# Node phase of a graph layer: gate and output bias folded into the weights, reciprocal square roots in pairs, one statistics instruction for two rows

### Which function is being tuned?

```python
def _layernorm(x, axis=-1, eps=1e-05):
    m = jnp.mean(x, axis=axis, keepdims=True)
    v = jnp.var(x, axis=axis, keepdims=True)
    return (x - m) / jnp.sqrt(v + eps)
...
    # second layer, on x1 = _layernorm(x + first layer)
    m = x @ W_n2m.T
    ...
    out = out.reshape(n, D_MSG)              # zero for a node without an edge
    x_r = m @ Wskip.T + bskip
    beta = jax.nn.sigmoid(jnp.concatenate([out, x_r, out - x_r], axis=-1) @ Wbeta.T)
    out = beta * x_r + (1.0 - beta) * out
    return out @ W_m2n.T
...
    x = _layernorm(x + _L0_gnn_ref(...), axis=-1)
    x = _layernorm(x + _L1_gnn_ref(...), axis=-1)
```

### Which lines change?

- Setup: VectorE no longer splits the node bias into three bfloat16 rows, and they are no longer moved by DMA. TensorE computes the mean of each column of w_node with the bias row, and VectorE adds it, so that each column sums to its bias. ScalarE's copy of the transposed rows adds 1.0, so that the product with the new weights holds the bias. The bias matmul of each row of the chunk is gone.
- First statistics: one instruction reads two rows interleaved (512 elements, neighbours 256 elements apart) and leaves mean and sum of squared deviations of each row, so the aggregation instructions and the copy ahead of them are gone; the factor 1/D moves into the addition of epsilon.
- Powers: the two power instructions of a chunk step (first norm of chunk c, second norm of chunk c-4) are one instruction over 8 values for each partition.
- Final scaling: GpSimd scales two rows instead of three, ScalarE two instead of one, both with the power itself; VectorE's separate product for ScalarE's row is gone. The squares go to a scratch buffer instead of the output buffer, and the store is issued one step earlier.

The diff, without the tile declarations and counters of the setup stage and the names of semaphores:

```diff
...
@@ -338,9 +341,11 @@
                                            f_tp[0:rows, b, a, :], flip[0:rows, P - rows:P])
                 for a in range(2):
                     for b, (t0, rows) in enumerate(blocks):
-                        last = t.transpose(banks[:, 4, a * 256 + t0:a * 256 + t0 + rows],
-                                           f_dir[0:rows, b, a, :], ident[0:rows, 0:rows])
-                done(last)
+                        t.transpose(banks[:, 4, a * 256 + t0:a * 256 + t0 + rows],
+                                    f_dir[0:rows, b, a, :], ident[0:rows, 0:rows])
+                for k in range(KD):
+                    t.matmul(banks[:, 7, 0:D + 1], mean_m[:], w_node[:, k, :], start=k == 0, stop=False)
+                done(t.matmul(banks[:, 7, 0:D + 1], mean_1[:], brow[:, 1, :], start=False, stop=True))
 
                 pe.wait_ge(dve_step, 6)
                 t.matmul(banks[:, 5, 0:T], flip[:], rt[:, 1, :], start=True, stop=True)
...
@@ -396,7 +401,7 @@
                 link(v.tensor_copy(w_e[0:R, 0:M], banks[0:R, 5, 0:P]))
                 link(v.tensor_copy(w_e[0:R, M:2 * M], banks[0:R, 5, 0:P]))
 
-                for i in range(2):
+                for i in range(1):
                     link(v.tensor_copy(bsplit[:, i, 0, :], brow[:, i, :]))
                     link(v.tensor_tensor(bres[:, i, :], brow[:, i, :], bsplit[:, i, 0, :], ALU.subtract))
                     link(v.tensor_copy(bsplit[:, i, 1, :], bres[:, i, :]))
@@ -417,6 +422,8 @@
                     link(v.tensor_copy(w_node[:, k, :], banks[:, k, 0:D + 1]))
                 dve.sem_inc(dve_step, 1)
                 dve.wait_ge(pe_step, 7)
+                for k in range(KD):
+                    link(v.tensor_tensor(w_node[:, k, :], w_node[:, k, :], banks[:, 7, 0:D + 1], ALU.add))
                 for a in range(4):
                     link(v.tensor_copy(pt[:, a, :], banks[:, a // 2, (a % 2) * 256:(a % 2) * 256 + T]))
                     link(v.tensor_copy(rt[:, a, :], banks[:, 2 + a // 2, (a % 2) * 256:(a % 2) * 256 + T]))
@@ -443,13 +450,12 @@
             @block.scalar
             def _(act):
                 act.wait_ge(dve_step, 5)
-                for i, t in enumerate((b_qx, b_node)):
-                    act.dma_start(t[:], bsplit[0:1, i, :, :]).then_inc(wr, 16)
+                act.dma_start(b_qx[:], bsplit[0:1, 0, :, :]).then_inc(wr, 16)
                 act.wait_ge(dve_step, 7)
                 for k in range(3):
                     for b, (t0, rows) in enumerate(blocks):
                         act.dma_start(maskd[k, t0:t0 + rows, :], mrow[0:rows, k, b, :]).then_inc(tables_stored, 16)
-                act.wait_ge(wr, 16 * 2)
+                act.wait_ge(wr, 16)
 
         def spread(ap, axis, shape):
 
...
@@ -507,16 +513,13 @@
             x2 = SS("node_x2", [P, U, G, D])
             xo = SS("node_out", [P, U, G, D])
             spare = SS("node_spare", [P, 1])
-            st = SS("node_stats", [P, 2, G, 6])
-            mv = SS("node_mean_var", [P, 2, G, 2])
-            var1 = SS("node_var1", [P, 2, G])
-            rstd1 = SS("node_rstd1", [P, 2, G])
+            st = SS("node_stats", [P, 2, G, 3])
+            var = SS("node_var", [P, 2, 2, G])
+            rstd = SS("node_rstd", [P, 2, 2, G])
             beta = SS("node_beta", [P, 2, G])
             ssq = SS("node_ssq", [P, 2, G])
-            var2 = SS("node_var2", [P, 2, G])
-            rstd2 = SS("node_rstd2", [P, 2, G])
-            last_factor = SS("node_scale", [P, 2, 1])
-            power = SS("node_power", [P, G])
+            squared = SS("node_squared", [P, G, D])
+            power = SS("node_power", [P, 2, G])
 
 
             rows = SS("m_rows", [P, G, D])
...
@@ -572,7 +575,7 @@
                     sem_wait(sp, gathered, c, k=16 * G)
                     sp.dma_start(chunk_of(xrows_c, c), rows[:].rearrange("p j d -> p (j d)")).then_inc(rows_stored, 16)
 
-                pipeline(sp, NGA, (load, 0), (store, 7), m=CH, slow=[(keep, 4)])
+                pipeline(sp, NGA, (load, 0), (store, 6), m=CH, slow=[(keep, 4)])
                 sp.wait_ge(rows_stored, 16 * CH)
                 for s in range(U):
                     sp.wait_ge(out_stored[s], 16 * len(range(s, NGA, U)))
@@ -583,29 +586,24 @@
 
                 def stats(c, slot, turn):
                     dve.wait_ge(x_in[slot], 16 * (turn + 1))
-                    for j in range(G):
-                        last = v.bn_stats(st[:, slot % 2, j, :], xin[:, slot, j, :])
+                    sem_wait(dve, x1_ready, c, back=2)
+                    for j in range(0, G, 2):
+                        last = v.bn_stats(st[:, slot % 2, j:j + 2, :].rearrange("p j s -> p (j s)"),
+                                          xin[:, slot, j:j + 2, :].rearrange("p j d -> p d j"))
                     last.then_inc(bn_done, 1)
 
                 def normalise(c, slot, turn):
-                    sem_wait(dve, rstd1_ready, c)
+                    sem_wait(dve, rstd_ready, c)
                     sem_wait(dve, x2_b, c, back=U)
                     for j in range(G):
-                        last = v.tensor_scalar(x1[:, slot, j, :], xin[:, slot, j, :], mv[:, slot % 2, j, 0:1],
-                                               rstd1[:, slot % 2, j:j + 1], ALU.subtract, ALU.mult)
+                        last = v.tensor_scalar(x1[:, slot, j, :], xin[:, slot, j, :], st[:, slot % 2, j, 1:2],
+                                               rstd[:, slot % 2, 0, j:j + 1], ALU.subtract, ALU.mult)
                     last.then_inc(x1_ready, 1)
 
-                def aggregate(c, slot, turn):
-                    h = slot % 2
+                def variance_1(c, slot, turn):
                     sem_wait(dve, bn_done, c)
-                    v.tensor_copy(spare[:], st[:, h, 0, 1:2])
-                    for j in range(G):
-                        last = v.bn_aggr(mv[:, h, j, :], st[:, h, j, :])
-                    last.then_inc(mv_ready, 1)
-
-                def variance_1(c, slot, turn):
-                    sem_wait(dve, mv_ready, c)
-                    v.tensor_scalar(var1[:, slot % 2, :], mv[:, slot % 2, :, 1], EPS, None, ALU.add).then_inc(var1_ready, 1)
+                    sem_wait(dve, rstd_ready, c, back=2)
+                    v.tensor_scalar(var[:, slot % 2, 0, :], st[:, slot % 2, :, 2], 1.0 / D, EPS, ALU.mult, ALU.add).then_inc(var1_ready, 1)
 
                 def residual(c, slot, turn, half):
 
@@ -628,15 +626,8 @@
                 def variance_2(c, slot, turn):
 
                     sem_wait(dve, ssq_ready, c, k=G)
-                    sem_wait(dve, rstd2_ready, c, back=2)
-                    v.tensor_scalar(var2[:, slot % 2, :], ssq[:, slot % 2, :], D * EPS, None, ALU.add).then_inc(var2_ready, 1)
-
-                def last_scale(c, slot, turn):
-
-                    sem_wait(dve, rstd2_ready, c)
-                    sem_wait(dve, last_ready, c, back=2)
-                    v.tensor_scalar(last_factor[:, slot % 2, :], rstd2[:, slot % 2, G - 1:G], float(D) ** 0.5, None, ALU.mult
-                                    ).then_inc(scale_ready, 1)
+                    sem_wait(dve, rstd_ready, c, back=2 - LATE)
+                    v.tensor_scalar(var[:, slot % 2, 1, :], ssq[:, slot % 2, :], 1.0 / D, EPS, ALU.mult, ALU.add).then_inc(var2_ready, 1)
 
                 def indices(c):
                     sem_wait(dve, gathered, c, k=16 * G, back=1)
@@ -659,7 +650,8 @@
                     sem_wait(dve, taken, c, k=2)
                     v.tensor_tensor(msgs[:, part(c), :], fd[:], rd[:], ALU.add).then_inc(msgs_ready, 1)
 
-                pipeline(dve, NGA, (stats, 0), (residual_a, 3), (last_scale, 5), (aggregate, 0), (variance_2, 4),
+                dve.wait_ge(power_set, 2)
+                pipeline(dve, NGA, (stats, 0), (residual_a, 3), (variance_2, LATE),
                          (normalise, 1), (variance_1, 0), (residual_b, 3), m=CH, slow=[(indices, 0), (places, 1), (combine, 5), (add_up, 6)])
                 dve.wait_ge(msgs_ready, CH)
                 n = [0]
@@ -680,24 +672,27 @@
             def _(pool):
                 g = nc.gpsimd
                 g.memset(power[:], -0.5).then_inc(power_set, 1)
-                pool.wait_ge(power_set, 1)
-
-                def rstd_1(c, slot, turn):
-                    sem_wait(pool, var1_ready, c)
-                    g.tensor_tensor(rstd1[:, slot % 2, :], var1[:, slot % 2, :], power[:], ALU.pow).then_inc(rstd1_ready, 1)
-
-                def rstd_2(c, slot, turn):
-                    sem_wait(pool, var2_ready, c)
-                    g.tensor_tensor(rstd2[:, slot % 2, :], var2[:, slot % 2, :], power[:], ALU.pow).then_inc(rstd2_ready, 1)
+                g.memset(var[:], 1.0).then_inc(power_set, 1)
+                pool.wait_ge(power_set, 2)
+
+                def rstds(c, slot, turn):
+
+                    if not (isinstance(c, int) and c >= NGA):
+                        sem_wait(pool, var1_ready, c)
```

(50 more changed lines are left out.)

### Where does the old version spend its time?

How to read it: one execution, slowest core, us unless ns; L and a number is a source line. 1 busy time by engine, 2 the same in 40 slices (tenths; PEclk the granted TensorE clock), 3 DMA queues, 4 the chain that set the end, 5 groups by cost and what they waited for, 6 DMA issues and landing times. The chain is left out here.

```text
span 3082.6 us, 57151 instructions
## 1 busy us (share of the span) xinstructions
PE 2801.9 (91%) x14271; PEld 2042.5 (66%) x14271; DVE 2346.3 (76%) x7817; ACT 1499.6 (49%) x4464; POOL 2087.6 (68%) x2282
## 2 busy tenths in 40 slices
PE   3999999999999999985878469999999999999994
PEld 2666666666666666654556247777777777777774
DVE  4777787777778777767999567777777778777752
ACT  0555555555555555555555234444444445454442
POOL 1788888888888888875565464666666676666422
PEclk7999999999999999996575678999888999999986
DMA  2566666666666666644555432222222222222100
GB/s 75 161 199 198 195 201 195 195 195 199 197 196 201 191 202 198 195 162 131 164 171 163 148 92 62 75 75 74 75 75 74 74 80 75 77 74 75 43 23 26
DMA packets 179334, 406.84 MB, mean 132 GB/s; under 512 B 66497, under 2 KB 84000, under 8 KB 179236
## 3 DMA queue, kind: packets, MB, share of 16 engines
q1 hardware_dynamic: 128400, 328.93, 33.7%
q0 software_dynamic: 50176, 76.79, 8.8%
q10 hardware_dynamic: 660, 0.15, 0.0%
HBM read 251.87 MB, written 180.12 MB: 140 GB/s over the span
## 5 line engine op out<-in xcount | busy, mean ns | idle before, releaser
L756 PE MATMUL banks<-w_node,node_xT 128*128 128x257 f32 x1568 | 550.5, 433 | 0.0
L754 PE MATMUL banks<-w_node,node_xT 128*128 128x257 f32 x1568 | 469.5, 381 | 1.1 <-ACT node_xT L793 1.1
L618 DVE SCALAR_TENSOR_TENSOR node_x<-banks,node_beta,node_x 128x256 f32<-128x256 f32 x784 | 340.4, 475 | 51.9 <-ACT node_beta L799 51.8
L799 ACT ACTIVATE node_beta<-banks 128x2 f32<-128x2 f32 x392 | 67.5, 172 | 573.3 <-PE banks L756 569.2
L816 ACT ACTIVATE node_out<-node_x 128x256 f32<-128x256 f32 x784 | 317.1, 406 | 3.3
L699 POOL TENSOR_SCALAR node_out<-node_x,node_rstd 128x256 f32<-128x256 f32 x588 | 281.6, 479 | 48.6 <-POOL node_rstd L691 0.8
L480 POOL DMA_INDIRECT out<-a_out,a_out_index x196 | 223.0, 1138 | 130.5 <-ACT a_out L1386 73.1
L756 PEld LDWEIGHTS banks<-w_node,node_xT 128*128 128x128 f32 x1568 | 233.5, 188 | 94.9 <-issue 0.4
L754 PEld LDWEIGHTS banks<-w_node,node_xT 128*128 128x128 f32 x1568 | 275.7, 191 | 27.9 <-ACT node_xT L793 1.5
L476 POOL DMA_INDIRECT s_rows<-in_x,s_index x196 | 196.8, 1004 | 133.6 <-DVE s_index L902 84.9
L587 DVE BATCH_NORM_STATS2 node_stats<-node_x 128x6 f32<-128x256 f32 x784 | 273.3, 409 | 12.4 <-DMA node_x<-in_x 12.4
(11 more groups left out here) (255 smaller groups left out, 6794.9 us busy)
## 6 DMA issues: line engine op xcount, KB each, us to landing
node_x<-in_x SPq DMA_DIRECT2D x196, 512.0 KB, 5.8
out<-node_out SPq DMA_DIRECT2D x195, 512.0 KB
src_rows<-m_rows SPq DMA_DIRECT2D x49, 512.0 KB
touched<-s_total SPq DMA_DIRECT2D x49, 512.0 KB
a_rows<-src_rows SPq DMA_DIRECT2D x49, 512.0 KB, 3.7
a_rows<-touched SPq DMA_DIRECT2D x49, 512.0 KB, 4.6
s_mask<-mask_rows SPq DMA_DIRECT2D x49, 128.0 KB
a_mask<-mask_rows SPq DMA_DIRECT2D x49, 128.0 KB
```

What stands on the lines that cost most here:

```text
L618: last = v.scalar_tensor_tensor(x2[:, slot, j, :], banks[:, 4 + j, 0:D], beta[:, h, j:j + 1], x1[:, slot, j, :], ALU.mult, ALU.add)
L754: t.matmul(y, xT[:, h, 0, j * P:(j + 1) * P], w_node[:, 0, :], start=True, stop=False)
L756: last = t.matmul(y, xT[:, h, 1, j * P:(j + 1) * P], w_node[:, 1, :], start=False, stop=True)
```

### How long did it take before?

| what | before |
|---|---|
| measured time, median of 3 | 3085.11 us |
| span of the profiled execution | 3082.6 us |
| TensorE busy in the whole span | 2801.9 us (91%) |
| VectorE / ScalarE / GpSimd busy in the whole span | 2346.3 / 1499.6 / 2087.6 us |
| 300 to 600 us (node phase), 300 us: TensorE busy | 300.00 us |
| same stretch: VectorE / ScalarE / GpSimd busy | 236.59 / 160.29 / 256.02 us |
| same stretch: granted TensorE clock, DMA share | 1.00, 0.64 |
| 1600 to 3080 us (edge phase), 1480 us: TensorE busy | 1323.30 us |
| same stretch: granted TensorE clock | 0.85 |

### What did the forecast say?

TensorE was taken to bound the node phase: from 3085 us, 166 us of bias matmuls over 196 chunks come off and 10 us of waits go back on, about 2929 us; predicted 2930 us, between 2900 and 2985.

### Faster or slower?

New time over old: 1.0602, so slower.

The changed kernel takes 3266.23 us, the median of 4 runs (3261.14 to 3270.8), beside 3083.35 us (3081.23 to 3087.29) for the kernel before: a ratio of 1.0602, 95% interval 1.0577 to 1.0628. It is 6% slower. In the profiled executions GpSimd's last scaling starts at 1579.5 us instead of 1383.1, 196 us later, while the whole span grew by 186 us (3268.8 beside 3082.6): the loss lies in the node phase.

What follows compares the result with a forecast made beforehand.

Steps and rivals of the forecast that it cites:

- TensorE stays the bound, with some waits now: Node phase: TensorE still sets the pace at 5.82 us a chunk; waits for ScalarE's second gate take 10 us off the gain.
- The bias matmul: TensorE, node phase: each holds 0.21 us, four a chunk 0.85 us, so removing them saves 166 us over 196 chunks.
- GpSimd at 4.8 us a chunk: GpSimd, node phase: one power of 1.64 us and one scaling fewer bring it from 5.7 to about 4.8 us a chunk.
- Both rivals that I named: Slow statistics on VectorE, about 3130 us (slower had 0.03), and a bias matmul worth little on TensorE, near 3000 us.
- Reading two rows 256 elements apart: Rival, VectorE's statistics: 1.8 us an instruction, 6.9 us a chunk, kernel about 3130 us; slower had a chance of 0.03.
- The other: Rival, TensorE: a bias matmul is worth only 0.11 us of streaming as weight loads show; near 3000 us, no own chance.

### Why was the prediction wrong?

The prediction was 2930 us, within 2900 to 2985, with a chance of 0.94 for faster: TensorE would stay the bound and each chunk save the bias matmuls; the kernel took 3266 us. The cause is the store's place in SyncE's order. **Issued one chunk earlier, with a lag of 6 instead of 7, the store holds back the load behind it until ScalarE's late scaling is done, and a ring of waits from load to load closes over two chunks instead of three.** With that lag alone set back the changed kernel took 3039.82 us instead of 3266.23; with that lag alone changed, the kernel before took 3253.14 us instead of 3076.70.

- **"TensorE stays the bound, with some waits now": this step failed.** It was argued from busy times, with 10 us for waits. The diff moved the store one step ahead, and I took this for a detail of buffers. I did not walk through what the load behind it then waits for. In the changed kernel VectorE's statistics waited 441 us for loads (12 before), though a load landed in 4.2 us, quicker than before (5.8). The ring was 16.7 us for two chunks where I traced it, 8.3 a chunk, and the chunks took 7.75 us on average (129 in 1000 us) instead of 6.67. The kernel before gave its load 6.6 us from issue to the next statistics, for a landing of 5.8: that was readable beforehand, and said that the load's lead had nothing to spare.
- **The clock lengthens the ring.** After 3.88 us of idleness TensorE's next four pairs of matmuls started 0.85 to 0.99 us apart, at a granted clock of 0.50 (813.50 to 818.90 us), which is the lower level (1.2 GHz); for the next chunk the clock was 1.00 again and pairs came every 0.43 to 0.51 us. Over 300 us the granted clock was 0.89 instead of 1.00. The Trainium skill, "TensorE: Matmul & The Clock Gate", section "HAM oscillation — how this bites in real kernels", describes a kernel that waits for a DMA in each tile and starts every tile throttled; this trace agrees for the chunk behind the long wait, not for the one after it. In the ring that was traced the lower level costs at most about 2.6 of the 16.7 us, an estimate: four pairs took 3.55 us instead of 1.75 and eight transposes 1.91 instead of 1.09. In the kernel before with the early store the clock was 0.95 to 0.97 and a chunk still took 7.56 us. So such a loss comes about without much loss of clock, and in the changed kernel the clock adds to it; how much in all wasn't separated. It is also open why the shorter work of TensorE gained nothing there: with the early store the old instructions took 3253.14 us and the new ones 3266.23, ratios of 1.0583 and 1.0602 with overlapping intervals.
- **The bias matmul: right that it goes, too small in size.** I took 0.21 us for each row, 166 us in all. In the kernel after, at full clock, a row took 0.87 us instead of 1.27, so TensorE saves 0.40 (four rows a chunk, 1.6 us). The float32 matmuls beside the bfloat16 one had taken 0.53 us a pair and take 0.43 without it. Why wasn't tested.
- **GpSimd at 4.8 us a chunk: wrong.** This too was a step towards "TensorE stays the bound". I took the scaling at its old 0.48 us. The diff dropped its second multiplication by a constant, and that instruction takes 0.92 to 0.98 us. Gaps of 0.7 us a chunk were not counted either. With the store set back, GpSimd went round in 6.45 us without a wait and was the bound, 3039.82 us. With a second multiplication, by 1.0, put in as well, it went round in 5.61 us and the kernel took 2868.41 us. Even without the early store, then, the forecast range of 2900 to 2985 would have been missed by one instruction's form, and on the other side by the larger saving once that was mended.
- **Both rivals that I named fell.** Reading two rows 256 elements apart costs nothing: 0.69 us for 512 elements, beside two of 0.41, where the rival had 1.8. The other had the bias matmul at only 0.11 us a row; it was worth 0.40. Neither rival touched the store's place, and slower had a chance of 0.03.

GpSimd's slower instruction was the rival for the main cause. It was ruled out by putting the two multiplications back while the store stayed early: 0.475 us an instruction, and still 3253.22 us. ScalarE's scaling moved to the front of its step, with the store early, gave 3044.49 us and took the wait for loads from 441 to 9 us. That leaves the chain through ScalarE's order as the cause, and not the early store's traffic.

### What carries over to other kernels?

Where loads and stores share one in-order queue, a store's lag is also a lag of the load behind it: before moving it, walk from the load through every engine's order back to what the store waits for, add up the durations, and divide by the number of chunks that the way spans. If that is near the present time of a chunk, a saving on an engine outside that way will not show (0.9 us a chunk less on GpSimd gave 13 us at most here, and 171 us once the way was longer by a chunk). Compare the time from a load's issue to its first reader with its landing time; where they are as close as the 6.6 and 5.8 us here, the lead is already used up.

### What did the runs show of the hardware?

- GpSimd's scaling of 128x256 float32 by a value for each partition took 0.92 us (0.98 with the store at lag 7) with one multiplication, and 0.475 us (0.53 at lag 7) with a second one by a constant added; nothing else was changed. The Trainium skill, "GPSIMD Engine Reference", section 4.1, calls GpSimd's elementwise work with one input roughly line-rate; that doesn't separate the two forms, and the measurement does, by a factor of 1.9.
- GpSimd's power over 8 values for each partition took 1.68 us, over 4 values 1.0 to 1.1 (1.20 where it was read in the kernel before with the early store), so pairing two saves about 0.4 us.
- VectorE's statistics of two rows read interleaved took 0.69 us, beside 0.41 for one row alone, and back to back 1.30 us for four rows beside 1.39.
- TensorE's float32 pairs of 257 columns came every 0.53 us beside a bfloat16 matmul and every 0.43 us without it, both at a granted clock of 1.00, and every 0.85 to 0.86 us (0.99 for the first) at 0.50.
